# A four-layer graph network on eight cores: the adjacency is also loaded transposed, the first output bias is made as a column, and all orders are new

### What does this kernel compute?

```python
def reference(x, adj, nodemask, ...):
    h = jnp.maximum(_layernorm(x, axis=-1), 0.0)
    x = x + _L0_gnn_ref(h, adj, ...)   # attention, 8 heads
    h = jnp.maximum(_layernorm(x, axis=-1), 0.0)
    x = x + _L1_gnn_ref(h, adj, ...)   # attention, 1 head
    h = jnp.maximum(_layernorm(x, axis=-1), 0.0)
    x = x + _L2_gnn_ref(h, adj, ...)   # (1 + eps) h + adj @ h, then two dense layers
    h = jnp.maximum(_layernorm(x, axis=-1), 0.0)
    x = x + _L3_gnn_ref(h, adj, nodemask, ...)   # five steps: aggregate, then a GRU cell
    return x

# _L0_gnn_ref
    feat_proj = (feats @ fc_w + fc_b)            # split into 8 heads
    logits = q + k^T; masked = leaky_relu(logits + (1 - adj) * NEG, 0.01)
    out = softmax(masked) @ feat_proj
    out = out @ fp_w + fp_b + feats              # fc_b reaches the output as fc_b @ fp_w
    return sigmoid(out)
# _L2_gnn_ref
    aggregated = einsum('bnm,bmd->bnd', adj, x)
    h = (1.0 + eps) * x + aggregated
    return relu(h @ W1 + b1) @ W2 + b2
# _L3_gnn_ref, five times
    agg = einsum('bij,bid->bjd', adj != 0, h @ weight[l]);  h = gru_cell(agg, h, ...)
```

### What was edited?

- The host hands over a second copy of the adjacency with each graph transposed (adj_t). One DMA at the end of the load queue brings all 16 graphs (1 MB) into adj_self. The 16 TensorE transposes (ADJ) are gone; ADJ is now an addition of the diagonal in place, from SBUF to SBUF, and all four stand in GpSimd's list.
- PO is two steps: eight matmuls of one column (plus one for the last bias) give the bias as a column; ScalarE spreads it over 128 columns; one matmul with the identity turns it into the row form. PF and its tile are gone.
- All four orders and all bank numbers are new. At the start, ScalarE's list has the first normalization (LA:0,0) ahead of the constants (PK:0); PB and HT:0,0 stand ahead of PQ on TensorE; KQ:0 stands between PG:0 and PG:1; S:0 comes before PW and behind PO:0. KB:0, NM:12 and NM:15 and some steps of the GRU go between VectorE and GpSimd. The last zero matmuls (PH:3) move from between XT:1 and XT:2 to the very end.

```diff
...
     "tensor": """
-        PH:0@0 PH:1@1 PH:2@0 PQ:0@2 HT:0,0@1 PB@0 PQ:1 PG:0@3 PG:1@4 KQ:0@2 PO@5 U:0@4,2 S:0@0,1 HT:0,1@3 PS@4 S:1@6,7 PW:0@2
-        PW:1@5 PW:2@0 U:1@1,6 U:2@7,1 S:2@6,7 S:3@2,3 KQ:1@4 ADJ:0@6 HT:0,2@7 U:3@2,3 PW:3@1 PT:0@6,4 KQ:2@7 S:4@5,6
...
-        GH:20@1 GI:19@7 GI:20@2 GU:19@6 GU:20@3 XT:1@2 PH:3@7 XT:2@3 XT:3@2 XT:4@7
+        PH:0@5 PH:1@2 PH:2@1 PB@7 HT:0,0@1 PQ:0@2 PQ:1 PG:0@0 KQ:0@1 PG:1@4 PO:0@2 S:0@1,2 PO:1@6 U:0@3,4 S:1@5,6 HT:0,1@7
+        U:1@4,1 PW:0@0 S:2@3,4 PS@2 PW:1@5 KQ:1@1 U:2@3,4 S:3@6,7 PT:0@1,2 S:4@6,7 PW:2@1 O:0@4 S:5@2,3 PT:1@6,7 U:3@5,0
...
+        GI:17@6 GI:18@5 XT:0@1 AG:19@7 GU:18@0 AG:20@4 GR:19@2 GH:19@7 GI:19@6 GR:20@3 GH:20@4 GI:20@2 GU:19@1 XT:1@7 GU:20@0
+        XT:2@4 XT:3@2 XT:4@5 PH:3@2
     "scalar": """
-        PX PF PK:0 LA:0,0 PQ HT:0,0 PG:0 PG:1 PB KQ:0 PL:0 LA:0,1 PO U:0,0 U:0,1 PL:1 HT:0,1 LA:0,2 LK:0 PW:0 PW:1
...
+        PX LA:0,0 PK:0 HT:0,0 PB PQ PG:0 KQ:0 PG:1 LA:0,1 PO:0 PL:0 PL:1 PO:1 PL:2 U:0,0 U:0,1 LK:0 HT:0,1 U:1,0 E:0 PS KQ:1
...
     "vector": """
-        LN:0,0 AL:0 AM:0 PK:1 LN:0,1 HT:0,0 PQ LN:0,2 PG:0 PG:1 KQ:0 KB:0,0 KB:0,1 S:0 S:1 PE PW:0 LN:0,3 SM:0 SM:1 PS
-        LK:1 HT:0,1 S:2 S:3 E:0 SM:2 SM:3 LK:2 U:2,1 ADJ:0 KQ:1 E:1 HT:0,2 PW:1 PT:0,0 PW:2 PT:0,1 E:2 PW:3 S:4 O:0
...
+        LN:0,0 HT:0,0 PK:1 AL:0 AM:0 PQ LN:0,1 PG:0 AM:1 KQ:0 PG:1 LN:0,2 PE S:0 SM:0 S:1 HT:0,1 U:1,1 S:2 LK:1 SM:1 E:0 SM:2
+        KQ:1 PS S:3 PT:0,0 LK:2 U:2,1 E:1 S:4 U:2,0 PW:0 PW:1 O:0 PT:1,0 PT:1,1 PW:2 SM:3 E:2 S:5 PW:3 HT:0,2 LK:4 LN:0,3 E:3
...
     "gpsimd": """
-        PC LN:0,0 LN:0,1 LN:0,2 XB:0 XB:1 LN:0,3 PL:0 PL:1 AM:1 NM:0,0 NM:0,1 KB:1,0 KB:1,1 NM:1,0 NM:1,1 NM:2,0
-        NM:2,1 NM:3,0 NM:3,1 KB:2,0 AM:2 NM:4,0 NM:4,1 KB:2,1 NM:5,0 NM:5,1 LN:1,0 LA:1,0 NM:6,0 NM:6,1 XB:2 AM:3
...
+        PC LN:0,0 LN:0,1 KB:0,0 KB:0,1 XB:0 PL:0 AL:1 LN:0,2 NM:0,0 NM:0,1 KB:1,1 KB:1,0 NM:1,0 NM:1,1 AM:2 NM:2,1 NM:2,0 PL:1
+        XB:1 NM:3,0 NM:3,1 LN:0,3 NM:4,1 ADJ:0 KB:2,1 KB:2,0 NM:4,0 NM:5,1 NM:5,0 AM:3 LN:1,0 LA:1,0 NM:6,1 NM:6,0 NM:7,1
+        NM:7,0 NM:8,1 NM:8,0 ADJ:2 KB:3,1 KB:3,0 NM:9,1 NM:9,0 XB:2 NM:10,0 NM:10,1 LN:2,0 XL:0 NM:11,1 NM:11,0 PL:2 LN:1,1
...
             "PG": lambda h: [(G_lo_ready, h)],
             "PQ": lambda half: [(wkq_lo_ready, 1)] if half == 0 else [],
             "PB": lambda: [(kq_bias_ready, 0)],
-            "PO": lambda: [(l0_bias_ready, 0)],
+            "PO": lambda part: [(l0_col_ready, 0) if part == 0 else (l0_bias_ready, 0)],
             "PS": lambda: [(src_dst_lo_ready, 0)],
             "PW": lambda l: [(wih_lo_ready, l)],
             "HT": lambda n, g: [(hT_lo[n], g)],
             "KQ": lambda g: [(kq_lo, 2 * g + 1)],
-            "ADJ": lambda g: [(adj_self_ready, g)],
             "S": lambda b: [(s_masked, b)] * 2,
             "U": lambda b: [(u_kept, b, 0), (u_kept, b, 1)],
             "PT": lambda b: [(probT_kept, b, 0), (probT_kept, b, 1)],
...
                 load_x(3)
                 load_adj(3)
                 sp.dma_start(b2_sb, spread_pack.partition_broadcast(128)).then_inc(spread_loaded.sem, 16)
+                sp.dma_start(adj_self[:, :, :].rearrange("p g (b j) -> p (g b) j", b=GB), adj_t.rearrange("b d n -> d b n"))\
+                    .then_inc(adj_t_loaded.sem, 16)
 
                 sp.wait_ge(*out_stored.at(S))
 
...
                         mm(ps, q_ind, qkb_sb[:, 0:1], start=False, stop=True).then_inc(kq_bias_product.sem, 1)
                     elif kind == "PO":
 
-                        pe.wait_ge(*row_loaded.at(0))
-                        pe.wait_ge(*fp_loaded.at(0))
-                        pe.wait_ge(*fcb_spread.at(0))
-                        for free in bank_free(st):
-                            pe.wait_ge(*free)
-                        ps = bank_of(st)[:, 0:D]
-                        for h in range(HEADS):
-                            mm(ps, fcb_rep[:, h, :], fpw_sb[:, h, :], start=(h == 0), stop=False)
-                        mm(ps, ones_row, fpb_sb, start=False, stop=True).then_inc(l0_bias_product.sem, 1)
+                        pe.wait_ge(*first_loaded.at(0))
+                        for free in bank_free(st):
+                            pe.wait_ge(*free)
+                        if st[1] == 0:
+                            pe.wait_ge(*row_loaded.at(0))
+                            pe.wait_ge(*fp_loaded.at(0))
+                            ps = bank_of(st)[:, 0:1]
+                            for h in range(HEADS):
+                                mm(ps, fpw_sb[:, h, :], fcb_sb[:, h:h + 1], start=(h == 0), stop=False)
+                            mm(ps, fpb_sb, ones_row[:, 0:1], start=False, stop=True).then_inc(l0_bias_product.sem, 1)
+                        else:
+                            pe.wait_ge(*l0_col_ready.at(0))
+                            mm(bank_of(st)[:, 0:D], l0_col[:, :], ident, start=True, stop=True)\
+                                .then_inc(l0_bias_product.sem, 1)
                     elif kind == "PS":
                         pe.wait_ge(*weights_loaded.at(0))
                         for free in bank_free(st):
...
                                                  hT_hi_t[0][:, g % 2, cols(j)], hT_lo_t[0][:, g % 2, cols(j)],
                                                  False, j == GB - 1)
                         last.then_inc(kq_ready.sem, 1)
-                    elif kind == "ADJ":
-                        g = st[1]
-                        pe.wait_ge(*first_loaded.at(0))
-                        pe.wait_ge(*adj_loaded[g].at(0))
-                        for free in bank_free(st):
-                            pe.wait_ge(*free)
-                        for b in range(GB):
-                            last = nc.tensor.transpose(bank_of(st)[:, cols(b)], adj_in[:, g, cols(b)], ident)
-                        last.then_inc(adjT_ready.sem, 1)
                     elif kind == "S":
 
                         b = st[1]
...
                         a.activation(four(q_rows[0:Q_ROWS, st[1]]),
                                      row_graph[0:Q_ROWS].unsqueeze(2).broadcast_to([Q_ROWS, GB, N]), ACT.Copy)\
                             .then_inc(const_set.sem("scalar"), 1)
-                    elif kind == "PF":
-                        act.wait_ge(*first_loaded.at(0))
-                        a.activation(fcb_rep[:, :, :], fcb_sb.unsqueeze(2).broadcast_to([128, HEADS, 128]), ACT.Copy)\
-                            .then_inc(fcb_spread.sem, 1)
                     elif kind == "PG":
                         half = st[1]
                         act.wait_ge(*G_product.at(half))
...
                         act.wait_ge(*kq_bias_product.at(0))
                         a.activation(kq_bias[:, :], bank_of(st)[:, 0:1], ACT.Copy).then_inc(kq_bias_ready.sem, 1)
                     elif kind == "PO":
-                        act.wait_ge(*l0_bias_product.at(0))
-                        a.activation(l0_bias[:, :], bank_of(st)[:, 0:D], ACT.Copy).then_inc(l0_bias_ready.sem, 1)
+                        act.wait_ge(*l0_bias_product.at(st[1]))
+                        if st[1] == 0:
+                            a.activation(l0_col[:, :], bank_of(st)[:, 0:1].broadcast_to([128, 128]), ACT.Copy)\
+                                .then_inc(l0_col_ready.sem, 1)
+                        else:
+                            a.activation(l0_bias[:, :], bank_of(st)[:, 0:D], ACT.Copy).then_inc(l0_bias_ready.sem, 1)
                     elif kind == "PS":
                         act.wait_ge(*src_dst_product.at(0))
                         a.activation(src_dst_hi[:, :, :], bank_of(st)[:, 0:2].unsqueeze(2).broadcast_to([128, 2, 128]),
...
                         else:
                             p.tensor_scalar(l1_mask[:, g, :], adj_in[:, g, :], 0.0, -9e15, ALU.is_le, ALU.mult)\
                                 .then_inc(l1_mask_ready.sem("gpsimd"), 1)
+                    elif kind == "ADJ":
+                        g = st[1]
+                        pool.wait_ge(*adj_t_loaded.at(0))
+                        pool.wait_ge(*eps_ready.at(1))
+                        p.tensor_tensor(four(adj_self[:, g, :]), four(adj_self[:, g, :]),
+                                        ident_eps[:, :].unsqueeze(1).broadcast_to([128, GB, N]), ALU.add)\
+                            .then_inc(adj_self_ready.sem("gpsimd"), 1)
                     elif kind == "XB":
                         g = st[1]
                         pool.wait_ge(*h_normed[0].at(g))
...
                             .then_inc(k_block.sem("vector"), 1)
                     elif kind == "ADJ":
                         g = st[1]
-                        dve.wait_ge(*adjT_ready.at(g))
+                        dve.wait_ge(*adj_t_loaded.at(0))
                         dve.wait_ge(*eps_ready.at(1))
-                        v.tensor_tensor(four(adj_self[:, g, :]), four(bank_of(st)[:, :]),
+                        v.tensor_tensor(four(adj_self[:, g, :]), four(adj_self[:, g, :]),
```

(29 more changed lines are left out.)

62 lines of the change are left out of this document (28 added, 34 removed).

### What does the profiler show before the change?

The page is one execution under the profiler, slowest core; times in us unless marked ns, Lnnn a source line. Parts: engine busy times, 40 slices in busy tenths (PEclk is TensorE's granted clock), DMA queues, the critical chain, the costliest instruction groups (busy, mean ns, idle before and its releaser), DMA issues.

```text
span 244.6 us, 5690 instructions; the slowest of 8 cores (242.3 to 244.6 us)
## 1 busy us (share of the span) xinstructions
PE 233.0 (95%) x1689; PEld 160.0 (65%) x1689; DVE 215.2 (88%) x734; ACT 202.3 (83%) x546; POOL 128.6 (53%) x149
## 2 busy tenths in 40 slices
...
GB/s 149 225 244 108 1 0 0 5 0 4 0 4 0 0 5 0 3 0 1 4 0 3 0 4 0 0 3 1 0 3 1 3 0 0 3 0 1 3 43 130
DMA packets 9951, 5.82 MB, mean 24 GB/s; under 512 B 321, under 2 KB 9793, under 8 KB 9922
## 3 DMA queue, kind: packets, MB, share of 16 engines
q1 hardware_dynamic: 7794, 4.42, 6.8%
...
HBM read 4.42 MB, written 1.05 MB: 22 GB/s over the span
## 4 chain that ended last, share of the span: by engine, by line
PE 82%; DVE 8%; ACT 4%; issue 3%; POOL 1%; DVEq 0%; ACTq 0%; POOLq 0%
PE banks L512 15%; PE banks L513 14%; PE banks L514 14%; PE banks L657 12%; PE banks L646 5%; PE banks L765 3%; PE banks L752 3%; PE banks L524 2%; DVE logit L1329 2%; PE banks L625 2%; PE banks L699 2%; PE banks L533 1%; PE banks L710 1%; PE banks L589 1%; DVE xw L1513 1%
## 5 line engine op out<-in xcount | busy, mean ns | idle before, releaser
L920 ACT ACTIVATE prob<-prob,negmax 128x128 f32<-128x128 f32 x128 | 49.5, 399 | 0.1
L1135 POOL TENSOR_TENSOR prob<-prob,rowinv 128x512 f32<-128x512 f32 x30 | 34.0, 1152 | 10.2 <-DVE rowinv L1353 10.0
L657 PE MATMUL banks<-u_t,probT 128*128 128x128 f32 x256 | 31.3, 277 | 0.0
L657 PEld LDWEIGHTS banks<-u_t,probT 128*128 128x128 f32 x256 | 30.1, 192 | 1.2 <-DVE probT L1359 0.2
L1329 DVE CUSTOM_DVE_ANT_0 logit<-banks,l_mask_t 128x128 f32<-128x128 f32 x128 | 28.0, 286 | 1.0 <-PE banks L625 1.0
L1183 POOL TENSOR_TENSOR hs_lo<-hs,hs_hi 128x512 f16<-128x512 f32 x10 | 12.5, 1250 | 29.9 <-DVE hs_hi L1507 12.0
L920 ACT ACTIVATION_READ_ACCUMULATOR prob<-prob,negmax 128x1 f32 x128 | 25.5, 199 | 0.0
L512 PE MATMUL banks<-agg_hi_t,wih_hi 128*128 128x512 f16 (+1 forms) x63 | 23.2, 369 | 0.4 <-DVE agg_lo_t L1446 0.4
L512 PE MATMUL banks<-hs_hi,whh_hi 128*128 128x512 f16 (+1 forms) x63 | 23.2, 369 | 0.1
L514 PE MATMUL banks<-hs_hi,whh_lo 128*128 128x512 f16 (+1 forms) x63 | 23.2, 369 | 0.0
L514 PE MATMUL banks<-agg_hi_t,wih_lo 128*128 128x512 f16 (+1 forms) x63 | 23.2, 369 | 0.0
...
## 6 DMA issues: line engine op xcount, KB each, us to landing
...
```

The source lines that it names most:

```text
L657: last = mm(bank_of(st)[:, 0:D], probT[:, b % RPT, cols(h)], u_t[:, b % RU, cols(h)], start=(h == 0), stop=(h == HEADS - 1))
L920: a.activation(prob[:, b % RP, cols(h)], prob[:, b % RP, cols(h)], ACT.Exp, scale=sign, bias=negmax[:, b % RP, h:h + 1], accum_out=rowsum[ ...
L1135: p.tensor_tensor(four(prob[:, b % RP, c]), four(prob[:, b % RP, c]), rowinv[:, b % RP, 4 * half:4 * half + 4].unsqueeze(2) .broadcast_to( ...
```

### How long did it take before?

| what | value |
|---|---|
| measured time, median of 2 | 247.49 us |
| profiled execution, its own time | 246.59 us |
| its span on the slowest core (core 0) | 244.6 us |
| spans of the 8 cores | 242.3 to 244.6 us |
| PE busy | 233.0 us, 95% |
| DVE busy | 215.2 us, 88% |
| ACT busy | 202.3 us, 83% |
| POOL busy | 128.6 us, 53% |
| chain that ended last, by engine | PE 82%, DVE 8%, ACT 4%, issue 3% |
| DMA | 5.82 MB, 4.42 MB of it read |
| mean granted TensorE clock, core 0 | 0.983 of full speed |

### What was expected?

TensorE was taken to bound the kernel from about 40 us on, but not between 20 and 40 us. Gains of 1.6 + 1.2 + 0.5 + 0.3 - 0.2 = 3.4 us gave 244.1 us, range 240.8 to 247.2 us.

### Did it help?

Run time went up by 8.9%.

The changed kernel takes 269.32 us (median of 11 runs), the kernel before 247.32 us in the same rounds: a ratio of 1.0894, interval 1.0854 to 1.0933. It is 22 us slower, and the predicted 244.1 us is missed by 25 us, on the other side. A few executions of any kernel here run in a slower state with a lower granted clock (278.1 us once for this one); the ratios leave them out.

What follows compares the result with a forecast made beforehand.

Steps and rivals of the forecast that it cites:

- This loosens the stretch from 20 to 60 us, worth perhaps 0.5 us: VectorE, 20 to 60 us: four additions of 0.68 us go to GpSimd, and two softmax scalings leave; gain perhaps 0.5 us.
- The way to the other side: Strongest case for slower: VectorE steps behind GpSimd's, TensorE stalling a few tenths throughout the GRU, 249 us; slower by over 2%: 0.05.
- Transposes off TensorE, 1.6 us: TensorE loses adjacency transposes, 2.4 us of records counted as 1.8 us of issue, one group before 40 us; gain 1.6 us.
- The start, 1.2 us: Before the first logits: spread off ScalarE, first chain about 0.7 us sooner, first logit product 1 to 2 us; counted 1.2 us.
- The row at 15.28 us: Profile row before the change, taken as the first logit product, which should start 1 to 2 us sooner.
- The bias step: On TensorE, no cheaper than its 2.0 us: eight weight loads stay, one small product is added; 0 to 0.3 us lost.
- The tail, 0.3 us: End of the kernel: the zero matmuls moved behind the tail gain 0.3 us.

### Why was the prediction wrong?

- **The main cause.** VectorE and GpSimd hold one another up where both want SBUF at the same time, and the one that starts second waits. The new orders make VectorE the second far more often. In the changed kernel 31 VectorE instructions are over 300 ns longer than their like, 24.6 us in sum; before there were 2, by 1.0 us. Twenty of the 31 have two SBUF inputs and stand beside a GpSimd operation that reads SBUF; eleven have one and are tensor_scalar operations or copies. With GpSimd's reading operations replaced by memsets as long as they are undisturbed, and all orders kept, the changed kernel took 249.0 us and not 269.3: about 20 of the 22 us. Memsets in the kernel before gave 248.6 us, so they make no kernel fast by themselves. How much of the 20 us is VectorE's waiting, and how much is GpSimd's own (it was busy 152.1 us instead of 139.1, so its results came later), the runs don't separate.
- **The step that failed** was the assumption under the whole sum, that an instruction takes under the new orders what it took under the old. "This loosens the stretch from 20 to 60 us, worth perhaps 0.5 us" took VectorE's lost work at 0.68 us an addition. In fact VectorE lost 22 instructions and gained 14.1 us of busy time. The work did get less: with GpSimd's reads gone the same 712 instructions kept VectorE busy 207.9 us, 7.3 less than before. What was put at nothing was the waiting. The short durations of the profile before belonged to orders in which the collisions fell on GpSimd (15 of its operations over 300 ns longer than their like, 7.7 us in sum), not to the instructions.
- **The way to the other side** was named, but far too small and with another mechanism: steps waiting for GpSimd's slower results, stalls of a few tenths at many places, 249 us, and a chance of 5% for slower by over 2%. The pattern of many small stalls came true; the loss is 22 us, not 1.5. GpSimd's own slowness doesn't make it: with memsets as long as its undisturbed operations the new orders took 249.0 us, and with 27 steps given back to VectorE and 9 to GpSimd still 271.8 us. The new orders are sensitive to it, though: with memsets of 1.38 us, longer than the 1.04 to 1.27 us of what they stood for, they took 262.9 us, the old orders 249.8 us.
- **Transposes off TensorE, 1.6 us.** They went, but that gain can't be seen. Under the orders of before, with the additions on VectorE, the new loads, additions and bias cost 3 us (251.0 us, ratio 1.013). The new addition in place is part of it: two of them took 2.55 us beside GpSimd, against 1.28 us when one input came from PSUM. The bias in two steps is another: its row came out later on ScalarE, GpSimd and then ScalarE's third normalization waited for it, and the stretch behind the first logits took 8.7 to 9.0 us on the cores instead of 7.7 to 8.3.
- **The start, 1.2 us.** The row at 15.28 us that the prediction calls the first logit product is the first key and query product; the first logit product starts at 21.48 us. The key and query product did start 1.1 us sooner in the median of the cores (13.79 against 14.88 us), as forecast, and 0.44 us sooner on the slowest core, where TensorE waited 2.07 us for weights. The first logits gained nothing: they reached VectorE at 21.0 us in the median against 20.8, as the second half of G was moved between the two, and one of the two logit products waited 0.30 us for the bank that held the bias column.
- **The bias step** was sized nearly right on TensorE: 1.84 us with one column against 2.0 us with 128, and one small product on top. What it does to ScalarE and GpSimd behind it was left out of the sum.
- **The tail, 0.3 us**, is not shown: no run moved the zero matmuls alone.
- **TensorE no longer sets the time**, as the forecast had it from 40 us on. It was idle 28.1 us instead of 11.6. Its busy time rose by 6.6 us (233.0 to 239.6) although it lost work, part of it at the lower clock of 1.2 GHz: from 20 to 40 us the granted clock was 0.83 of full speed instead of 1.00. From 33 to 36 us it had worked only 1.28 of 3 us, and from 36 to 39 us the granted clock was 0.50. The run with memsets of the same durations also has 0.83 from 20 to 40 us, so this is hardly a part of the 20 us that it gives back.

What stays open: how the 20 us divide between VectorE's waits and GpSimd's; why the first logits came at 22.5 us in the median of the cores, against 20.8 us, with the new loads and bias under the old orders (21.2 and 21.6 us in the two memset runs of the kernel before); and whether the new orders could win with the collisions taken out by hand. Without GpSimd's reads they were no faster than the old ones (249.0 against 248.6 us).
